# One convolution block with its norm inside it, and router, gates and experts of two mixture layers in one block each

### What is the reference?

```python
# L0_xattn, after its attention (32 sequences of 56 tokens, 64 poles in each of 128 channels)
h = norm(x) * scale_in(text) + shift_in(text)          # modulated by the attended text
kern[l] = 2 * Re(sum_n C_n * exp(dt * A_n) ** l)       # l = 0..55, one value for each channel and lag
y = causal_conv(h, kern) + D_skip * h
y = y * scale_out(text) + shift_out(text) + norm(x)
z = layernorm(y) * g + b
out = feed_forward(z) + ...

# L0_ffn: one shared expert, and 8 routed ones
logits = x @ Wr
gate = top2(softmax(logits)), divided by its sum, scattered to [tokens, 8]
x += shared(x) + sum_e gate[:, e] * expert_e(x)

# L1_ffn: 8 routed experts, gate = softmax over the top 2 of (x @ Wr + br)
```

### What does the change do?

In the convolution block TensorE takes 20 lags in place of 16, the last four in a second pass over the portions. Ahead of them it multiplies a constant matrix 24 times into a bank that nothing reads. The first matrix products come in another order, and VectorE computes the exponential of the step size before it masks the text. The joining, modulation and residual go by portions, and the norm that was a block of its own now runs in the same block behind them, portion by portion. In both mixture layers the router and gates share one block with the experts: the first expert's weights are loaded with the norm, its first products stand between the logits and the turning of the gates, the gates are turned by 14 products with a zero-padded stationary tile of 32 columns into four partition groups, VectorE moves them out of PSUM in two copies, and they are stored in four pieces.

```diff
 def mixture(k, name, experts, func, gates_name):
@@ norm_and_load
-            (lower8[:, :], k.dram["lower8"])])
-        gates_to_dram(k, st, wr[:, :], br[:, :], lower8[:, :], gates_dram)
+            (lower8[:, :], k.dram["lower8"]),
+            (wp[:, 0, :], k.dram[name + "_e"][0:D, :])])
@@ sync
+                def store_gates():
+                    sp.wait_ge(moved, 2)
+                    for g in range(4):
+                        n = min(4, J - g * 4) * D
+                        sp.dma_start(gates_dram[:, g * 4 * D:g * 4 * D + n], gt[EP * g:EP * g + E, 0:n]).then_inc(stored, 16)
+                    sp.wait_ge(stored, 64)
...
-                    sp.dma_start(wp[:, par, :], k.dram[name + "_e"][bass.ds(e * D, D), :]).then_inc(weights_in[par], 16)
+                    if known_zero(e):
+                        sp.sem_inc(weights_in[par], 16)
+                        sp.dma_start(wp[:, 1, :], k.dram[name + "_e"][D:2 * D, :]).then_inc(weights_in[1], 16)
+                        store_gates()
+                    elif not isinstance(e, int) or e > 1:
+                        sp.dma_start(wp[:, par, :], k.dram[name + "_e"][bass.ds(e * D, D), :]).then_inc(weights_in[par], 16)
@@ tensor
+                def turn_gates():
+                    pe.wait_ge(gap_set, 1)
+                    pe.wait_ge(gates_ready, 1)
+                    for jj in range(4):
+                        for g in range(4):
+                            if g * 4 + jj < J:
+                                mm = pe.matmul(k.bank(GATE_BANK, jj * D, (jj + 1) * D, p0=EP * g, p1=EP * g + EP),
+                                               l[:, g * 4 + jj, :], k.ident[:, :], start=True, stop=True)
+                    mm.then_inc(turned, 1)
...
                 def body(e, par):
                     if known_zero(e):
+                        logits()
                         up(e, par, 0)
                     for c in range(NCH):
+                        if known_zero(e) and c == 1:
+                            turn_gates()
                         if c + 1 < NCH:
                             up(e, par, c + 1)
@@ scalar
                     for c in range(NCH):
+                        if known_zero(e) and c == 2:
+                            act.wait_ge(shifted, 1)
+                            act.activation(l[:, :, 0:E], l[:, :, 0:E], ACT.Exp).then_inc(exp_done, 1)
@@ vector
+                def gates():
...
+                    dve.tensor_tensor(lg, lg, top, ALU.mult).then_inc(gates_ready, 1)
+                    dve.wait_ge(turned, 1)
+                    dve.tensor_copy(gt[:, 0:2 * D], k.bank(GATE_BANK, 0, 2 * D)).then_inc(moved, 1)
+                    dve.tensor_copy(gt[0:3 * EP, 2 * D:4 * D], k.bank(GATE_BANK, 2 * D, 4 * D, p1=3 * EP)).then_inc(moved, 1)
                 def body(e, par):
+                    if known_zero(e):
+                        gates()

-PE_LAGS = 16
+FIRST_LAGS = 16
+PE_LAGS = 20
+KEPT = 24

-def film_and_convolve(k, vec, s4, wv, wfilm, tmask, cm, ct, xi, y):
+def film_and_convolve(k, vec, s4, wv, wfilm, tmask, cm, ct, xi, y, normed_y):
@@ tensor
                 for c in range(NCH):
+                    pe.matmul(k.bank(c), wv, cm[:, ch(c)], start=True, stop=True).then_inc(ct_ready, 1)
                     pe.matmul(k.bank(4 + c), k.centre[:, :], k.xn[:, ch(c)], start=True, stop=True).then_inc(centred, 1)
-                for c in range(NCH):
-                    pe.matmul(k.bank(c), wv, cm[:, ch(c)], start=True, stop=True).then_inc(ct_ready, 1)
...
                 pe.wait_ge(film_moved, 4 * NCH)
+                for _ in range(KEPT):
+                    pe.matmul(k.bank(4), k.ident[:, :], ct[:, ch(0)], start=True, stop=True)
...
                 for c in range(NCH):
-                    out3 = k.bank(c).rearrange("p (b t) -> p b t", t=S)
-                    for lag in range(PE_LAGS):
+                    for lag in range(FIRST_LAGS):
...
+                        lag_product(c, lag)
+                for c in range(NCH):
+                    for lag in range(FIRST_LAGS, PE_LAGS):
...
+                        mm = lag_product(c, lag)
                     mm.then_inc(conv_ready, 1)
+
+                def variance(c):
+                    pe.wait_ge(squared2, c + 1)
+                    pe.matmul(k.bank(c), k.avg[:, :], square[:, ch(c)], start=True, stop=True).then_inc(var_ready2, 1)
+                for c in range(NCH):
+                    pe.wait_ge(y_ready, c + 1)
+                    pe.matmul(k.bank(4 + c), k.centre[:, :], y[:, ch(c)], start=True, stop=True).then_inc(centred2, 1)
+                    if c >= 1:
+                        variance(c - 1)
+                variance(NCH - 1)
@@ scalar
+                act.preload_act_table_set("natural_log_exp_and_others")
+                def deviation(c):
...
+                for c in range(NCH):
+                    act.wait_ge(centred2, c + 1)
+                    act.activation(square[:, ch(c)], k.bank(4 + c), ACT.Square).then_inc(squared2, 1)
+                    if c >= 2:
+                        deviation(c - 2)
+                deviation(NCH - 2)
+                deviation(NCH - 1)
@@ vector
-                for c in range(NCH):
-                    dve.wait_ge(ct_ready, c + 1)
-                    own(dve.tensor_tensor(ct[:, ch(c)], k.bank(c), tmask[:, ch(c)], ALU.mult))
-                    dve.sem_inc(ct_masked, 1)
                 precise_exp(own, dve, dt, S4["mag"][:, 0:1], S4["n"][:, 0:1], S4["r"][:, 0:1], bits[:, 0:1])
...
+                for c in range(NCH):
+                    dve.wait_ge(ct_ready, c + 1)
+                    own(dve.tensor_tensor(ct[:, ch(c)], k.bank(c), tmask[:, ch(c)], ALU.mult))
+                    dve.sem_inc(ct_masked, 1)
+                precise_exp(own, dve, S4["ar"], S4["mag"], S4["n"], S4["r"], bits[:, :])
...
                 for c in range(NCH):
                     dve.wait_ge(conv_ready, c + 1)
                     own(dve.tensor_tensor(y[:, ch(c)], y[:, ch(c)], k.bank(c), ALU.add))
-                own(dve.tensor_tensor(y[:, :], y[:, :], mod[2][:, :], ALU.mult))
-                own(dve.tensor_tensor(y[:, :], y[:, :], mod[3][:, :], ALU.add))
-                own(dve.tensor_tensor(y[:, :], y[:, :], k.xn[:, :], ALU.add))
+                    own(dve.tensor_tensor(y[:, ch(c)], y[:, ch(c)], mod[2][:, ch(c)], ALU.mult))
+                    own(dve.tensor_tensor(y[:, ch(c)], y[:, ch(c)], mod[3][:, ch(c)], ALU.add))
+                    own(dve.tensor_tensor(y[:, ch(c)], y[:, ch(c)], k.xn[:, ch(c)], ALU.add))
+                    dve.sem_inc(y_ready, 1)
+                for c in range(NCH):
+                    dve.wait_ge(rstd_ready2, c + 1)
+                    own(dve.scalar_tensor_tensor(out=normed_y[:, ch(c)], in0=k.bank(4 + c), scalar=vec[:, 4:5], in1=square[:, ch(c)],
+                                                 op0=ALU.mult, op1=ALU.mult))
+                    own(dve.tensor_scalar(normed_y[:, ch(c)], normed_y[:, ch(c)], vec[:, 5:6], None, ALU.add))

 def film_conv_layer(k):
-        film_and_convolve(k, vec, s4, wv[:, :], wfilm, tmask, cm[0:DC, :], ct, xi, y)
-        layer_norm(k, y, xi, vec[:, 4:5], vec[:, 5:6])
+        film_and_convolve(k, vec, s4, wv[:, :], wfilm, tmask, cm[0:DC, :], ct, xi, y, xi)
```

More of the change, by code:

```diff
@@ L1634, in top2_mask @@
     own(dve.tensor_scalar(mask, rank, 1.5, None, ALU.is_lt))
[L1637 to L1690, removed]
@@ L1699, in mixture @@
     PACK = FF + FC * D + FC + 1
+    E = 8
+    J = T // D
+    EP = 32
+    LOGIT_BANK, GATE_BANK = 6, 7
     with ExitStack() as st:
+        l = k.sb(st, "logits", [D, J, EP])
+        gr = k.sb(st, "greater", [D, J, E, E])
+        eq = k.sb(st, "equal", [D, J, E, E])
+        rk = k.sb(st, "rank", [D, J, E])
+        mk = k.sb(st, "mask", [D, J, E])
+        mx = k.sb(st, "top", [D, J])
+        gt = k.sb(st, "gates_t", [D, 4 * D])
         wr = k.sb(st, "router", [D, 8])
@@ L1721, in over_experts @@
                 body(e, e % 2)
-        names = ("weights_in0", "weights_in1", "gate_in0", "gate_in1", "up_ready", "hidden_ready", "down_ready", "down_read", "own_s")
-        with signals(nc, *names) as (weights_in0, weights_in1, gate_in0, gate_in1, up_ready, hidden_ready, down_ready, down_read, own_s), \
-                nc.Block() as block:
+        names = ("gap_set", "logits_ready", "shifted", "exp_done", "gates_ready", "turned", "moved", "stored",
+                 "weights_in0", "weights_in1", "gate_in0", "gate_in1", "up_ready", "hidden_ready", "down_ready", "down_read", "own_s")
+        with signals(nc, *names) as (gap_set, logits_ready, shifted, exp_done, gates_ready, turned, moved, stored,
+                                     weights_in0, weights_in1, gate_in0, gate_in1, up_ready, hidden_ready, down_ready, down_read,
+                                     own_s), nc.Block() as block:
             weights_in, gate_in = (weights_in0, weights_in1), (gate_in0, gate_in1)
@@ L1757, in _, with logits @@
                 over_experts(sp, body)
```

(73 more changed lines are left out.)

### Where does the old version spend its time?

One profiled execution on the slowest core, in us unless ns is written; L12 is line 12 of the kernel. 1 busy time (PEld: TensorE's weight loads), 2 busy tenths in 40 slices (PEclk: granted clock), 3 DMA queues, 4 the chain that ended last, 5 costly groups with the idle time before them and its releaser, 6 DMA issues. The chain is left out here.

```text
span 4279.0 us, 78952 instructions
## 1 busy us (share of the span) xinstructions
PE 3767.8 (88%) x29399; PEld 2352.0 (55%) x29399; DVE 2280.2 (53%) x4828; ACT 1844.5 (43%) x2793; POOL 1364.9 (32%) x869
## 2 busy tenths in 40 slices
PE   6998986779879999896898999999999978888788
PEld 2675765335457777453554455555555555554444
DVE  3778785622355555223996455554555355454633
ACT  4665653234444443345231234444444346555522
POOL 0554541000020000000663466767767622111200
PEclk7999996889989999898999999999999989999899
DMA  2222220011003322110000000000000000000076
GB/s 54 61 71 60 65 60 6 0 35 67 17 24 87 87 84 69 55 54 14 1 1 13 17 17 22 16 16 22 16 16 21 1 16 1 8 8 5 1 191 168
DMA packets 51608, 165.50 MB, mean 39 GB/s; under 512 B 18842, under 2 KB 20701, under 8 KB 51341
## 3 DMA queue, kind: packets, MB, share of 16 engines
q1 hardware_dynamic: 51469, 163.69, 13.8%
HBM read 162.41 MB, written 1.22 MB: 38 GB/s over the span
## 5 line engine op out<-in xcount | busy, mean ns | idle before, releaser
L1302 DVE TENSOR_REDUCE max_parts<-ps 112x3 f32<-112x1500 f32 x256 | 440.7, 1721 | 503.8 <-PE ps L1128 503.8
L1071 POOL TENSOR_TENSOR added_probs<-added_probs,probs_t 125x1792 f32<-125x1792 f32 x128 | 509.4, 3980 | 54.2 <-ACT probs_t L1279 44.6
L1279 ACT ACTIVATE probs_t<-ps 125x1792 f32<-125x1792 f32 x192 | 319.4, 1664 | 471.7 <-PE ps L1154 471.7
L1128 PE MATMUL ps<-keys_t,q_masked 32*112 32x500 f32 x1536 | 279.3, 617 | 42.5 <-DVE max_parts L1302 30.5
L1151 PE MATMUL ps<-q_masked,keys_t 32*125 32x224 f32 x3072 | 297.6, 369 | 1.9 <-ACT probs_t L1279 0.4
L1797 ACT ACTIVATE hidden<-ps,expert_w 128x448 f32<-128x448 f32 x272 | 172.2, 633 | 240.0 <-PE ps L1768 216.8
L2688 POOL TENSOR_SCALAR scores<-scores,top 112x1500 f32<-112x1500 f32 x32 | 178.0, 5563 | 305.6 <-DVEq L2913 305.6
L2428 POOL TENSOR_TENSOR faded<-state,work 128x256 f32<-128x256 f32 x112 | 125.7, 1123 | 446.4 <-DVE state L2530 352.9
L1154 PE MATMUL ps<-neg_max_rows,ones 1*125 1x224 f32 x3072 | 260.9, 349 | 0.0
L1768 PE MATMUL ps<-x_norm,expert_w 128*128 128x448 f32 x544 | 220.2, 549 | 16.1 <-DMA expert_w<-in_L0f_e 8.1
L1151 PEld LDWEIGHTS ps<-q_masked,keys_t 32*125 32x125 f32 x3072 | 171.5, 181 | 96.1 <-issue 51.4
(11 more groups left out here) (482 smaller groups left out, 7668.0 us busy)
## 6 DMA issues: line engine op xcount, KB each, us to landing
ctx_t<-in_ctx_t SPq DMA_DIRECT2D x64, 562.5 KB, 4.3
ctx_cols<-in_ctx_t SPq DMA_DIRECT2D x64, 562.5 KB, 4.4
ctx_r<-in_ctx_r SPq DMA_DIRECT2D x64, 509.2 KB
ctx_rows<-in_ctx_r SPq DMA_DIRECT2D x32, 509.2 KB
gate_rows<-gates_l SPq DMA_DIRECT2D x16, 896.0 KB, 5.4
expert_w<-in_L0f_e SPq DMA_DIRECT2D x9, 514.5 KB, 3.7
expert_w<-in_L1f_e SPq DMA_DIRECT2D x8, 514.5 KB, 3.6
ctx_r<-in_ctx_r SPq DMA_DIRECT2D x64, 59.1 KB
```

Source lines behind the costliest of these rows:

```text
L1071: pool.tensor_tensor(added[:, :, :, :], before, pt[:, u % 3], ALU.add).then_inc(units_added, 1)
L1128: mm = pe.matmul(k.bank(MAX_BANK + i % 3, 0, K3, p1=R), qm[group(g), par, at:at + R], kt[group(g), par, c * K3:(c + 1) * K3], start=True, ...
L1279: act.activation(pt[:, u % 3], score_banks(), ACT.Exp).then_inc(exp_done, 1)
L1302: dve.tensor_reduce(parts[:, par, 3 * w:3 * w + 3], k.ps[0:R, MAX_BANK:MAX_BANK + 3, 0:K3], AX.X, ALU.max).then_inc(tops_read, 1)
```

### What were the times without the change?

| | before |
|---|---|
| median of 3 runs | 4281.46 us (4281.41 to 4286.93) |
| the profiled execution: its time / its span | 4280.82 us / 4279.0 us |
| granted TensorE clock, mean | 0.938 |
| PE busy | 3767.8 us (88%) |
| DVE busy | 2280.2 us (53%) |
| ACT busy | 1844.5 us (43%) |
| POOL busy | 1364.9 us (32%) |

### What happened to the run time?

Faster: a run takes 1.2% less time than it did.

| | before | changed |
|---|---|---|
| median | 4281.43 us (4 runs) | 4234.27 us (4 runs, 4221.94 to 4236.88) |
| ratio, 95% interval | | 0.9884, 0.9869 to 0.9900 |
| span of the profiled execution | 4279.0 us | 4231.2 us |
| granted clock, mean (share of full speed) | 0.938 | 0.945 |
| PE / DVE busy | 3767.8 / 2280.2 us | 3793.4 / 2275.7 us |

A forecast was written before the change was run, and what follows sets the result against it. The prediction took three serial stretches to set the end: the convolution block, limited by VectorE, and two mixture layers. Gains of 16 + 14 + 14 = 44 us gave 4238 us, between 4225 and 4256.

The forecast's parts named there:

- VectorE limits the convolution block, and four lags less save 6 us: Convolution block: VectorE works without pause up to 812.19 us; dropping its four longest of 40 shifted passes saves 6 us.
- The step-size exponential moves into a wait and brings the chain 4 us forward: Convolution block: the exponential moves into VectorE's 5.5 us wait, bringing the whole chain about 4 us forward.
- The norm and the joining save 6 us: Behind the convolution: the 13.9 us norm shrinks to a tail of about 6.5, less 1.2 for joining: 6 us.
- Twenty lags fit only because TensorE starts warm: Convolution block: TensorE's 16 extra products fit only from a warm start; before, first lags ran at granted clock 0.59.
- 14 us in each mixture: Both mixture layers: of the 19.6 us between logits and first expert product, turning and short waits stay; 14 us gained each.
- What the stages lose the kernel loses: Convolution block and both mixtures: all three are serial stretches on the path setting the end, so their savings count fully.
- The way to the other side: Constant products at half clock delay lags 18 us, gates stall the first expert: near 4290 us; chance of slower 0.02.

The follow-up runs named there:

- gates first: The changed kernel with the gates' exponential and turning put ahead of the first expert's products; 4239.8 us, ratio 0.9907 to the kernel before.
- turned twice: The changed kernel with each mixture's 14 turning products first done additionally into one partition group; 4353.2 us, ratio 1.0156 to the kernel before.

### Why was the forecast right, and where its terms were off?

The forecast was 4238 us, a gain of 44; measured were 4234.27 us, a gain of 47.2. The main cause is that in two mixture layers TensorE's first expert products now follow the router's logits at once, where 19.6 and 19.5 us lay between them; TensorE had been idle for 16.5 and 16.4 us of those, and turned the gates in the rest. The two layers' stages fell by 17.2 and 19.1 us, and the mixtures changed alone, with 24 idle-time products put in so that a later loop's code lay in a good place, gave 33.8 us (21 to 46). The second cause is VectorE's shorter chain in the convolution block, whose stage fell by 14.1 us; changed alone it gave 16.7 us (11 to 22). The two add up to 50.5 us, the whole's 47.2 within their intervals.

- *VectorE limits the convolution block, and four lags less save 6 us.* Right: its shifted passes shrank from 36.8 to 30.8 us. It found TensorE's sums ready and never waited for them.
- *The step-size exponential moves into a wait and brings the chain 4 us forward.* Right: the lag kernel was complete 4.1 us earlier on the clock of the trace, 3.8 us if the 0.3 us by which that trace was ahead are taken off.
- *The norm and the joining save 6 us.* 4.7. The norm behind the last portion is 7.1 us in place of 13.9, but the joining by portions costs 10.8 in place of 8.8: 2.1 us, not the 1.2 that were put in. With a wait of 0.5 us ahead of the passes, this is why the block gave 14.1 and not 16 us.
- *Twenty lags fit only because TensorE starts warm.* Wrong, though no number hung on it. Without the 24 constant products the last lag started 2.8 us later, VectorE did not wait, and the kernel took the same time (ratio 0.9885 with an interval of 0.9866 to 0.9904, against 0.9884). The products ran in 18.3 us, at a granted clock of 1.00, as forecast.
- *14 us in each mixture.* The mechanism was right, and this is the term that was mis-sized: 17.2 and 19.1 us. From the logits to the down products of the second portion the gain was 18.2 and 20.5 us, and the rest of each stage gave 1.0 and 1.4 us back, at a granted clock of 0.99 in place of 1.00. Three things make the difference to 14. The turning of the gates was put at 3 us and took 1.07, because its 14 products go into four partition groups: added a second time and into one group, the same products took 3.0 us, 2.8 times as long. The waits for the exponential and for the gate rows were put at 2 to 3 us; TensorE waited 0.62 us in the first layer and about 0.1 in the second. And in the second layer the logits (4.7 in place of 6.0 us) and the first products (7.95 in place of 8.8) met a higher clock (granted 0.66 in place of 0.51, and 0.76 in place of 0.69).
- *What the stages lose the kernel loses.* Nearly: 50.4 us in the stages came out as 47.2. The rest went between the stages, for the most part in the clock, in the unchanged projection ahead of the second mixture, which took 3.25 us at a granted clock of 1.00 before and 6.0 us at 0.53 after, behind the same idle time.
- *The way to the other side.* The forecast looked for it in the constant products and in the gates. The real one was elsewhere: the same mixtures with the old convolution block made the kernel 1.5% slower, by 83 us in a loop some 400 us further on that neither touches (the attention of the third layer). That the whole change was spared was neither foreseen nor argued for: the forecast's number came true in part by luck.

Where that comes from was tested both ways. The traces show one packet of 16 KB for every 256 TensorE instructions, four instructions to a float32 product, two to a transpose, and 1,636 to a pass of the loop. Counted with these in the kernels' programs, in blocks of 256 from TensorE's first instruction, the loop lies in blocks 44.6 to 51.0 before and 45.4 to 51.8 after, seven blocks each. With the mixtures alone it is 44.8 to 51.2, eight blocks, and the loop takes 1098.6 us in place of 1015.3. With 96 idle-time instructions ahead of it (45.2 to 51.6, seven blocks) it takes 1015.2, and with 112 more in the whole change (45.8 to 52.2, eight blocks) 1134.1. The other three kernels fit too: 45.2 to 51.6 with the convolution block alone, 45.0 to 51.4 without the 24 constant products, 45.4 to 51.8 with the gates ahead of the first expert, seven blocks and 1015 to 1017 us each.

The traces bear the shifts out. When the loop first branched back, TensorE had executed this many instructions more than in the kernel before; beside it, how many instructions later in the program the loop starts by the count. The two agree within 6 instructions.

| kernel | by the trace | by the count | loop, us |
|---|---|---|---|
| mixtures alone | 54 | 50 | 1098.6 |
| without constant products | 116 | 110 | 1015.3 |
| mixtures alone, padded | 150 | 146 | 1015.2 |
| convolution alone | 158 | 156 | 1016.9 |
| changed; gates first | 212 | 206 | 1015.4 |
| turned twice | 324 | 318 | 1134.1 |

Packets of 16 KB of program in a stretch of 980 us of it were 13 or 14 where the loop has seven blocks, and 83 and 93 where it has eight. In the kernel before, the loop ran from 2560 to 3340 us without one packet; turned twice, 81 came between 2560 and 3275. So in these eight kernels a loop that touches seven blocks was kept, and one that touches eight was fetched again, though in part only (with the 112 added instructions, 2495 to 2560 and 3275 to 3340 us went by without a packet, at a granted clock of 1.00).

So the place of the code is shown as the cause: the kernel with the mixtures alone and its padded form differ only in 24 products that stand in an idle stretch some 1,600 us ahead of the loop. That it is the eighth block, and not the shift by itself, is inferred: no trace shows where a block's edges lie. But the loop was slow at 44.8 and 45.8 and fast at 44.6, 45.0, 45.2 and 45.4, which no plain shift gives, and all eight kernels fit only if the edges lie within some ten instructions of where the count puts them.

### What carries over to other kernels?

When blocks are joined, price each term that stays behind by what its own form costs: here the turning into four partition groups took 1.07 us and not 3, and VectorE's wait of 6.62 us for the gate rows cost nothing, because TensorE was the limit and did not share it. Look also at where long loops come to lie: by the count the changed kernel ends its loop at 51.8 of 52 blocks, some 50 instructions short of an eighth block, and the one without the constant products starts it 8 instructions behind an edge. After any edit compare the instruction packets in the big loops; if they jumped, pad the stream in an idle stretch before judging the edit (24 products gave 86 us back). Differences of some 3 us between two kernels can be clock alone; judge a local change by its stage.

### What did the runs show of the hardware that was not expected?

- A loop of 1,636 instructions on TensorE took 1015 to 1017 us in six kernels and 1099 and 1134 us in two, by where it lies in the program. With the longer times go 70 to 79 more packets of 16 KB, waits of up to 3.2 us on "issue" (no other engine ends them), and a granted clock of 0.94 and 0.92 over the loop in place of 1.00. Most of the loss goes with the clock: the same 12,412 records kept TensorE busy for 1036 and 1061 us in place of 973 (973 / 0.94 = 1035), and its idle time grew by 21 and 31 us.
- 14 float32 products of 128 columns with a stationary tile of 32 columns took 3.0 us into one partition group and 1.07 us spread over four, both at a granted clock of 1.00.
- The same eight records behind the same idle time of 1.5 us ran once at a granted clock of 1.00 and once at 0.53 (3.25 and 6.0 us).
